# Block sweep: whole fp32 transposes, silu taken from PSUM by ScalarE, and the softmax's exponential from tanh

## The edit

Three things change in `block_sweep`. A tile is transposed whole, in fp32 (2 transposes in place of 4 matmuls), and split behind the transpose: ScalarE casts the high part out of PSUM, VectorE subtracts it from the same PSUM bank to get the low part. This is done for queries, first-layer results, normed rows and `feat`. The silu is one `Silu` activation on ScalarE, in place of a `Sigmoid` and a multiplication on VectorE. The softmax's exponential is (1 + t) / (1 - t) with t = tanh(x / 2), in place of two sigmoids.

```diff
+        def turned(bank):
+            return bank[:, 0:KT * TP].rearrange("p (k t) -> p k t", k=KT)[:, :, 0:TOK]
+        def low_turned(parts, bank):
+            return nc.vector.tensor_tensor(parts[:, LO], turned(bank), parts[:, HI], ALU.subtract)
...  # ScalarE
-                        nc.scalar.activation(rsg[:, 0, :], bank_za(s)[0:TOK, 0:D],
-                                             ACT.Sigmoid).then_inc(sga_ready, 1)
+                        nc.scalar.activation(rsl[:, 0, :], bank_za(s)[0:TOK, 0:D],
+                                             ACT.Silu).then_inc(sla_ready, 1)
...
-                        nc.scalar.copy(q_t[:, :, :, :].rearrange("p h k t -> p (h k t)"),
-                                       bank_q(s)[:, 0:4 * TP]).then_inc(qt_ready, 1)
-                    b = s.tile(0)
-                    if b is not None:
...
-                        nc.scalar.copy(qs[:, HI, :], qin[:, b % 4, :]).then_inc(qh_ready, 1)
+                        nc.scalar.copy(q_t[:, HI, :, 0:TOK], turned(bank_q(s))).then_inc(qth_ready, 1)
...
-                        nc.scalar.activation(sig[:, 0, :], logit[:, :], ACT.Sigmoid)
-                        nc.scalar.activation(sig[:, 1, :], logit[:, :], ACT.Sigmoid,
-                                             scale=-1.0).then_inc(sig_ready, 1)
+                        nc.scalar.activation(half[:, :], logit[:, :], ACT.Tanh, scale=0.5).then_inc(half_ready, 1)
...  # VectorE
-                        nc.vector.tensor_tensor(rs[:, :], bank_za(s)[0:TOK, 0:D], rsg[:, 0, :],
-                                                ALU.mult).then_inc(sa_ready, 1)
-                        dve.wait_ge(sa_ready, s.m(b))
-                        nc.vector.tensor_tensor(q1[:, b % 3, :], qin[:, b % 4, :], rs[:, :],
+                        nc.vector.tensor_tensor(q1[:, b % 3, :], qin[:, b % 4, :], rsl[:, 0, :],
                                                 ALU.add).then_inc(q1_ready, 1)
+                    b = s.tile(1)
+                    if b is not None:
+                        dve.wait_ge(qth_ready, s.m(b))
+                        low_turned(q_t[:, :, :, 0:TOK], bank_q(s)).then_inc(qt_ready, 1)
...  # TensorE
                 def transposes(dst, src):
-                    for h in (HI, LO):
-                        for k in range(KT):
-                            at = (h * KT + k) * TP
-                            last = mm(dst[:, at:at + TP], src[:, h, k * 128:(k + 1) * 128],
-                                      eye_r[0:TOK, :], start=True, stop=True, skip_group_check=True)
+                    for k in range(KT):
+                        last = nc.tensor.transpose(dst[:, k * TP:k * TP + TOK], src[:, k * 128:(k + 1) * 128],
+                                                   eye[0:TOK, 0:TOK])
                     return last
...
-                        pe.wait_ge(ql_ready, s.m(b))
+                        pe.wait_ge(q_loaded[b % 4], s.J * 32 + 16 * (b // 4 + 1))
...
-                        transposes(bank_q(s), qs).then_inc(qt_filled, 1)
+                        transposes(bank_q(s), qin[:, b % 4, :]).then_inc(qt_filled, 1)
```

More of the change, by code:

```diff
@@ L965, in block_sweep @@
         qin = sb("qin", [TOK, 4, D])
-        qs = sb("qs", [TOK, 2, D], F32R)
         q_t = sb("q_t", [128, 2, KT, TP], F32R)
-        rsg = sb("rsg", [TOK, 2, D])
+        rsl = sb("rsl", [TOK, 2, D])
         rs = sb("rs", [TOK, D])
         q1 = sb("q1", [TOK, 3, D])
-        q1s = sb("q1s", [TOK, 2, D], F32R)
         q1_t = sb("q1_t", [128, 2, KT, TP], F32R)
@@ L974, in block_sweep @@
         feat = sb("feat", [TOK, D])
-        xn2s = sb("xn2s", [TOK, 2, D], F32R)
         stats = sb("stats2", [TOK, 6])
@@ L985, in block_sweep @@
         top = sb("top", [TOK, 1])
-        sig = sb("sig", [TOK, 2, E])
+        half = sb("half", [TOK, E])
+        below = sb("below", [TOK, E])
         total = sb("total", [TOK, 1])
@@ L1005, in block_sweep @@
         h_loaded = [sem(f"h_loaded{b}") for b in range(B)]
-        qh_ready = sem("qh_ready")
-        ql_ready = sem("ql_ready")
         qt_filled = sem("qt_filled")
+        qth_ready = sem("qth_ready")
         qt_ready = sem("qt_ready")
         za_filled = sem("za_filled")
-        sga_ready = sem("sga_ready")
-        sa_ready = sem("sa_ready")
+        sla_ready = sem("sla_ready")
         q1_ready = sem("q1_ready")
-        q1h_ready = sem("q1h_ready")
-        q1l_ready = sem("q1l_ready")
         q1t_filled = sem("q1t_filled")
+        q1th_ready = sem("q1th_ready")
         q1t_ready = sem("q1t_ready")
         zb_filled = sem("zb_filled")
-        sgb_ready = sem("sgb_ready")
-        sb_ready = sem("sb_ready")
+        slb_ready = sem("slb_ready")
         r_ready = sem("r_ready")
@@ L1027, in block_sweep @@
         xn_ready = sem("xn2_ready")
-        xnh_ready = sem("xn2h_ready")
-        xnl_ready = sem("xn2l_ready")
         xt_filled = sem("xt2_filled")
+        xth_ready = sem("xt2h_ready")
         xt_ready = sem("xt2_ready")
         feat_added = sem("feat_added")
-        feath_ready = sem("feath_ready")
-        featl_ready = sem("featl_ready")
         featt_filled = sem("featt_filled")
+        featth_ready = sem("featth_ready")
         featt_ready = sem("featt_ready")
@@ L1038, in block_sweep @@
         soft_v = sem("soft_v")
-        sig_ready = sem("sig_ready")
+        half_ready = sem("half_tanh_ready")
         gate_t_filled = sem("gate_t_filled")
@@ L1055, in block_sweep @@
         out_stored = [sem(f"out_stored{g}") for g in range(2)]
-        SOFT = 8
+        SOFT = 9
         ADDS = B - 1
@@ L1211, in step @@
                         elif s.has_m(-1):
-                            po.wait_ge(featl_ready, s.J)
+                            po.wait_ge(featt_filled, s.J)
                         po.tensor_tensor(feat[:, :], xn2[:, 0, :] if b == 1 else feat[:, :], xn2[:, b % 2, :],
@@ L1248, in normed_copies @@
                             act.wait_ge(copied[b // GRP], s.J * 16)
-                        nc.scalar.copy(xt_new[:, :, :, b, :].rearrange("p h k t -> p (h k) t"),
-                                       bank_x(s)[:, 0:4 * TP].rearrange("p (c t) -> p c t", t=TP)[:, :, 0:TOK]
-                                       ).then_inc(xt_ready, 1)
+                        nc.scalar.copy(xt_new[:, HI, :, b, :], turned(bank_x(s))).then_inc(xth_ready, 1)
                     if retrieves(s) and s.i == 14:
@@ L1255, in normed_copies @@
                         act.wait_ge(zb_filled, s.m(B - 1))
-                        nc.scalar.copy(q1_t[:, :, :, :].rearrange("p h k t -> p (h k t)"),
-                                       bank_x(s)[:, 0:4 * TP]).then_inc(featt_ready, 1)
+                        nc.scalar.copy(q1_t[:, HI, :, 0:TOK], turned(bank_x(s))).then_inc(featth_ready, 1)
                 def step(s):
@@ L1263, in step @@
                         if s.has_m(b - 1):
-                            act.wait_ge(sa_ready, s.m(b - 1))
-                        nc.scalar.activation(rsg[:, 0, :], bank_za(s)[0:TOK, 0:D],
-                                             ACT.Sigmoid).then_inc(sga_ready, 1)
+                            act.wait_ge(q1_ready, s.m(b - 1))
+                        nc.scalar.activation(rsl[:, 0, :], bank_za(s)[0:TOK, 0:D],
+                                             ACT.Silu).then_inc(sla_ready, 1)
                     b = s.tile(1)
@@ L1271, in step @@
                             act.wait_ge(za_filled, s.m(b - 1))
-                        nc.scalar.copy(q_t[:, :, :, :].rearrange("p h k t -> p (h k t)"),
-                                       bank_q(s)[:, 0:4 * TP]).then_inc(qt_ready, 1)
-                    b = s.tile(0)
-                    if b is not None:
-                        act.wait_ge(q_loaded[b % 4], s.J * 32 + 16 * (b // 4 + 1))
-                        if s.has_m(b - 1):
-                            act.wait_ge(qt_filled, s.m(b - 1))
-                        nc.scalar.copy(qs[:, HI, :], qin[:, b % 4, :]).then_inc(qh_ready, 1)
+                        nc.scalar.copy(q_t[:, HI, :, 0:TOK], turned(bank_q(s))).then_inc(qth_ready, 1)
                     if not alone(s):
@@ L1293, in step @@
                         if s.has_m(b - 1):
-                            act.wait_ge(sb_ready, s.m(b - 1))
-                        nc.scalar.activation(rsg[:, 1, :], p_z[0:TOK, 0:D], ACT.Sigmoid).then_inc(sgb_ready, 1)
+                            act.wait_ge(r_ready, s.m(b - 1))
+                        nc.scalar.activation(rsl[:, 1, :], p_z[0:TOK, 0:D], ACT.Silu).then_inc(slb_ready, 1)
                     b = s.tile(3)
@@ L1302, in step @@
                             act.wait_ge(logits_filled, s.J)
[L1303 to L1318, removed]
+                        nc.scalar.copy(q1_t[:, HI, :, 0:TOK], turned(p_t)).then_inc(q1th_ready, 1)
                     for n in weight_jobs(s, 1):
@@ L1328, in step @@
                         relu(s, 0, p_1, 0, h1f, h1s, l1_filled, (l2_filled, s.n(1, 2)), h1l_ready, h1h_ready)
```

(73 more changed lines are left out.)

## What the kernel has to compute

```python
# retrieval: two residual layers with the updated weights
x = queries
for i in range(2):
    x = x + silu(x @ nWs[i] + nbs[i])
h = h + x
# dense mixture of 8 experts, 256 -> 256 -> 256 -> 256
xn = layernorm(h)
feat = mean(xn, axis=0)                       # over the 8 sequences
w = softmax(feat @ Wr + br)
y = relu(bn1(einsum('bfd,edh->bfeh', xn, W1) + b1))
y = relu(bn2(einsum('bfeh,ehk->bfek', y, W2) + b2))
y = einsum('bfeh,ehd->bfed', y, Wo) + bo
out = h + einsum('bfed,fe->bfd', y, w)
```

## Baseline

| what | value |
|---|---|
| time, median of 3 runs | 2953.7 us (2951.29 to 2954.44) |
| the profiled execution's own time | 2954.85 us |
| its span in the profile | 2953.0 us |
| TensorE matmul, busy over the span | 2702.0 us (92%) |
| VectorE, ScalarE, GpSimd busy | 2049.0, 1747.5, 700.1 us |
| 1200 to 2000 us: TensorE, VectorE, ScalarE busy | 797.97, 519.10, 572.61 us of 800 |
| 1200 to 2000 us: TensorE's granted clock | 1.00 |
| 1000 to 1200 us: TensorE busy, granted clock | 178.99 us of 200, 0.88 |
| 900 to 1000 us: TensorE busy, granted clock | 68.63 us of 100, 0.81 |

### Profiler output for the unedited kernel

The page is one execution under the profiler, slowest core; times in us unless marked ns, Lnnn a source line. Parts: engine busy times, 40 slices in busy tenths (PEclk is TensorE's granted clock), DMA queues, the critical chain, the costliest instruction groups (busy, mean ns, idle before and its releaser), DMA issues.

```text
span 2953.0 us, 51153 instructions
## 1 busy us (share of the span) xinstructions
PE 2702.0 (92%) x16320; PEld 2353.0 (80%) x16320; DVE 2049.0 (69%) x4603; ACT 1747.5 (59%) x3454; POOL 700.1 (24%) x1082
## 2 busy tenths in 40 slices
PE   4878787787889589999999999999999999999998
PEld 3667666666677579898989898898989898989987
DVE  5978797797987756575767666666657575666654
ACT  2433343343343557776767777777777676767665
POOL 6554454454552321011010010111101101010000
PEclk8999999999999689999999999999999999999999
DMA  3111111111110410111100010101011110001000
GB/s 107 59 69 47 48 59 58 54 61 40 68 35 23 121 49 25 39 32 37 36 24 25 26 46 26 47 25 47 25 40 32 37 36 29 25 22 45 22 22 15
DMA packets 79640, 124.34 MB, mean 42 GB/s; under 512 B 3963, under 2 KB 72362, under 8 KB 77354
## 3 DMA queue, kind: packets, MB, share of 16 engines
q1 hardware_dynamic: 79354, 120.87, 12.7%
HBM read 59.42 MB, written 36.86 MB: 33 GB/s over the span
## 4 chain that ended last, share of the span: by engine, by line
PE 64%; issue 1%; POOL 1%; DVE 0%; ACT 0%; DMA 0%; SPq 0%; ACTq 0%; DVEq 0%; POOLq 0%
PE p L1491 55%; PE p_z L1491 5%; PE p_t L1499 4%; PE p_z L1549 1%; POOL ffn_w L1220 0%; PE p_z L1563 0%; PE p L1499 0%; POOL rstd L1203 0%; DMA qin<-q_dram 0%; POOL feat L1214 0%; POOL var_eps L1198 0%; DVE xn L1430 0%; PE p_z L1559 0%; ACT q_t L1272 0%; ACT xt_new L1249 0%
## 5 line engine op out<-in xcount | busy, mean ns | idle before, releaser
L1491 PE MATMUL p<-ffn_w,h2s 128*125 128x256 f32 x4608 | 601.8, 282 | 7.0 <-issue 4.5
L1491 PEld LDWEIGHTS p<-ffn_w,h2s 128*125 128x125 f32 x4608 | 575.6, 186 | 28.4 <-issue 12.1
L1491 PE MATMUL p<-h1s,ffn_w 128*128 128x500 f32 x2304 | 560.9, 392 | 1.0 <-DVE h1s L1363 1.0
L1491 PE MATMUL p<-xt_use,ffn_w 128*128 128x500 f32 x2304 | 558.4, 391 | 0.0
L1363 DVE TENSOR_TENSOR h2s<-h2f,h2s 128x500 fp32r<-128x500 f32 x384 | 261.9, 682 | 426.6 <-ACT h2s L1240 426.5
L1491 PEld LDWEIGHTS p<-xt_use,ffn_w 128*128 128x128 f32 x2304 | 427.5, 189 | 79.9
L1491 PEld LDWEIGHTS p<-h1s,ffn_w 128*128 128x128 f32 x2304 | 420.5, 189 | 76.8 <-DVE h1s L1363 1.2
L1235 ACT ACTIVATE h2f<-p,bn_shift,bn_scale 128x500 f32<-128x500 f32 x384 | 295.3, 769 | 249.8 <-PE p L1491 249.8
L1363 DVE TENSOR_TENSOR h1s<-h1f,h1s 128x500 fp32r<-128x500 f32 x384 | 260.5, 678 | 176.2 <-ACT h1s L1240 174.9
L1356 DVE SCALAR_TENSOR_TENSOR acc<-p,gate,acc 125x256 f32<-125x256 f32 x768 | 327.7, 475 | 53.0 <-PE p L1491 42.4
L1235 ACT ACTIVATE h1f<-p,bn_shift,bn_scale 128x500 f32<-128x500 f32 x384 | 297.8, 776 | 11.1 <-PE p L1491 11.1
(11 more groups left out here) (213 smaller groups left out, 4434.3 us busy)
## 6 DMA issues: line engine op xcount, KB each, us to landing
xt_use<-xt_new SPq DMA_DIRECT2D x24, 1000.0 KB, 10.3
h_dram<-hbuf SPq DMA_DIRECT2D x24, 500.0 KB
q_dram<-qbuf SPq DMA_DIRECT2D x96, 125.0 KB
qin<-q_dram SPq DMA_DIRECT2D x96, 125.0 KB
res<-h_dram SPq DMA_DIRECT2D x96, 125.0 KB
out_dram<-acc SPq DMA_DIRECT2D x24, 500.0 KB
rows<-in_x_dram SPq DMA_DIRECT2D x8, 1250.0 KB
rows<-in_x_dram SPq DMA_DIRECT2D x8, 1000.0 KB
```

What stands on the lines that cost most here:

```text
L1491: last = mm(dst, left(h, k), right(g, k), start=start and n == 1, stop=stop and n == 3 * KT, skip_group_check=True)
```

## Forecast, written ahead of the run

TensorE was taken to bound the block sweep: 55 us saved at dense transposes plus 3 us in the first macro step, about 58 us, less 3 us for a new wait, gave 55 us less: 2899 us, range 2878 to 2924.

## Timing with the edit

The edit saved 2.5% of the run time.

The changed kernel takes 2878.0 us (2876.75 to 2881.59, 4 runs), against 2954.07 us for the kernel before in the same comparison: a ratio of 0.9745, 95% interval 0.9728 to 0.9762, or 76 us less.

A forecast was written before the change was run, and what follows sets the result against it.

The forecast's parts named there:

- The bound: Block sweep: TensorE, busy 797.97 of 800 us from 1200 to 2000 us, sets the time; only its own work counts.
- The price of the pair: Dense block sweep: two fp32 transposes hold TensorE 0.19 us against 0.39 us for four matmuls; 275 x 0.20 = 55 us saved.
- the dense row: Gradient sweep, dense stretch: two whole fp32 transposes seen to hold TensorE's stream for 0.13 us.
- The new wait: Shared bank p_t: normed transposes wait for the low part's subtraction, 33 times about 0.2 us, 7 us; 3 us taken.
- The removed multiplications buy slack, not time: Block sweep: silu multiplications removed from VectorE, 416 ns each, save no time because only TensorE's work counts.
- The first macro step: Start of block sweep, TensorE idle a third of the time: shorter chains of other engines save 3 us.
- The strongest way to a slower kernel: Every transpose waits for the new subtraction on its bank: 113 us less 55 us saved, about 3012 us; slower given 0.04.

## Review

### Why the prediction was right, and what it mis-sized

The forecast was 2899 us with a range that began at 2878 us, and 2878.0 us was measured: the direction and the mechanism came out, the gain was 76 us in place of 55 us, and that it still fell on the edge of the range was luck.

**The bound was right.** The prediction said that TensorE's stream alone decides in the block sweep, since it was busy 797.97 of 800 us there. The main cause of the 76 us is that each of the 275 transposes of the dense part (the block sweep from the end of its first macro step on) takes two matmuls of TensorE in place of four: they held the stream for 111.1 us before and 41.5 us after. Two fp32r matmuls in place of the two fp32 transposes gave the same time (ratio to before 0.9759 against 0.9745), so it is the count, not the fp32 form.

**The price of the pair was too high.** This is the largest miss, and it is one of size. The prediction had seen 0.27 us for two transposes after a wait and 0.13 us in a dense stretch, and took 0.19 us though it had called the block sweep dense; the mean was 0.151 us. The saving at the transposes is 0.253 us a tile, 69.6 us in place of 55 us. But some of it is handed on: the matmul right behind a pair takes 0.03 us longer than before, some 8 us in all. With that part a pair costs about 0.18 us, so the dense row alone would have been too low, and a price of the instruction without its neighbour is not the whole price. Against this, ten gaps in TensorE's stream, in nine of the macro steps of the kernel before and 4.5 us in all, are gone; the profile names nothing that TensorE waited for in them, the prediction did not have them, and why they went was not tried. All else together, these two included, gave 2.2 us back.

**The new wait was the right one, and it came about as small as it was put.** The prediction saw that in three steps of sixteen a normed row's transpose must wait for the subtraction on the shared bank, counted 33 such waits at about 0.2 us, and took 3 us of them, without a reason for the half. In the changed kernel the subtraction ends 1.61 us after the start of the query's transposes, and TensorE starts the normed row's 0.05 us behind it, at 1.66 us; with the subtraction moved ahead it starts at 1.63 us and holds the stream for 0.14 us in place of 0.20 us. That is some 0.09 us in 33 places, 3 us in all, too short for the profile's list of waits; the sums above contain it. The place was reasoned; that the size came out was luck. With the transposes changed but the sigmoid and the multiplication kept, exactly 33 waits stood in the list, 18.6 us in all, and the kernel took 2904.8 us.

**"The removed multiplications buy slack, not time" was half right.** Silu and tanh alone, on the old transposes, changed nothing that can be measured (ratio 0.9992, 0.9982 to 1.0002). But on top of the new transposes they are worth some 25 us, because they take one operation out of the line in front of the subtraction: a later macro step took 155.2 us with the multiplication and 153.2 us without it. That it is the order and not the load was shown by moving the subtraction ahead of the multiplication and the addition: 2879.3 us with the multiplication still in place. Some 7 of the 25 us are not the multiplication's own time: in 22 of the 33 places the addition between it and the subtraction took 0.75 us in place of 0.42 us. So slack was time here, as the change itself had made a new deadline on VectorE. The prediction argued that slack away in one sentence and needed it in another.

**The first macro step** was put at 3 us and gave 7.3 us (95.3 to 88.0 us). TensorE was busy for 47.4 of the 95.3 us before, so idle for half of it and not for a third, as the prediction had it. The transposes alone gave 4.5 us of it, the Silu and tanh alone 2.2 us. Chains of several engines pace it, and the cut between them was not followed further. One piece can be seen, though how much of it reached the end of the macro step was not tried: ScalarE loaded its tables twice before, the second time, 1283 ns, for the first `Sigmoid`; after, it loads them once, for a `Silu` at the start of the kernel, and neither `Silu` nor `Tanh` asks for another. The Trainium skill ("ScalarE: Activation LUTs", section "Table sets: the hidden batching unit") says that tables come in sets and that a function outside the set at hand costs a load; the trace agrees. The Trainium skill ("ScalarE: Activation LUTs", section "What ACT_TABLE_LOAD costs") gives about 1.28 us for the load and, with a drain, about 2.66 us for the whole switch; the trace has the 1.28 us and no drain, and the `Sigmoid` starts 0.01 us behind the load.

**The rest**, 2.6 us of the difference of the two traces, lies before the block sweep in unchanged code; the kernels tried with the same code there differ by as much. The sum: 69.6 - 2.2 + 7.3 + 2.6 = 77.3 us in the traces. The strongest way to a slower kernel, every transpose waiting for its subtraction, had the right mechanism; only 33 of 275 transposes followed closely enough on another to meet it.

### What to carry to other kernels

Price an instruction on a full engine by the distance from its start to the next start, in a stretch as dense as the one it will go to, and prove the price with the count alone changed, since a part of it may show up in the instruction behind. When a step of work moves to an engine that has time to spare, look for the deadline that the move makes there, and put the new step in that engine's order by the deadline: here one operation in front of it cost some 25 us, on an engine that is a third idle. Two parts of a change that gave 50 us one by one and 76 us together were here the sign of such a deadline.

### What the runs showed of the hardware

A transpose of 125 x 128 fp32 elements shows 270 to 280 ns as its mean duration in the dense part, but a pair holds TensorE's stream for only 0.151 us, and hands 0.03 us on to the matmul behind it; the granted clock was 1.00 from 1200 to 2650 us. The Trainium skill ("TensorE: Matmul & The Clock Gate", section "Part 4: PE-mode transpose") gives about 275 ns for one of 128 x 128 in a kernel, measured on bf16. The trace has much the same duration, and shows that it is not the price in a stream: two of them, start to next start, take little over half of one's duration.

VectorE's addition for `q1` took 0.75 us in 33 of 88 places of the dense part in the kernel with the transposes alone, and 0.42 us in the other 55. In each of the 33, GpSimd's addition for `feat` had begun some 0.26 us earlier and was still under way (1735.64 to 1736.37 in the step shown above); it was under way at the start of none of the 55. In the changed kernel GpSimd's addition begins behind VectorE's, and all 88 took 0.42 us or less. Whether the one slows the other was not tried apart from this.
